# Segment sums of a chunked scan: a masked product per unit against one product of prefix sums and ones

## What was changed

For each sequence and each direction the rates of all chunks and heads are laid out in four groups of 32 columns. One accumulated pair of full-precision products gives their prefix sums (suffix sums for the backward direction), transposed: a row for each direction, chunk and head, four times over. ScalarE writes the rounded part, VectorE the rest with signs, so that `prefix` holds signed rounded parts and rests, beside ones. GpSimd spreads it by selection columns into `right` (four heads, with ones) and `left` (eight units), both rounded. A unit's segment sums are then one product of `left` of the unit and `right`, in one pass. Outside the triangle the exponents can be positive, so VectorE takes the minimum of the exponential and 1 as it multiplies by `gm`. The small sums of `mx_sums` are issued two at a time within one convolution instead of one at a time within two, and ScalarE's exponentials of them come before its second tap. Waits of the PSUM bank that the prefix product uses are added where it is used again (`l0_u`, `mx_squares`).

```diff
 TAPPED = (TAPS - 1) * DIRECT
 PLAIN = INNER + DIRECT * P
 
-IDENT, AFTER, BEFORE, UPTO, FROM, ONES = range(6)
+IDENT, AFTER, BEFORE, UPTO, FROM, ONES, SELECT = range(7)
 
 
 def shape_constants():
     k = np.arange(P)[:, None]
     j = np.arange(P)[None, :]
-    return np.stack([k == j, k > j, k < j, k <= j, k >= j, k + j >= 0], 1).astype(np.float32)
+    block, c, d, h = k // 32, k // 8 % NT, k // HEADS % 2, k % HEADS
+    select = np.zeros((P, P))
+    for u in range(STEPS):
+        select[:, u:u + 1] = (c == unit(u)[1]) & (d == unit(u)[0])
+    for q in range(HEADS):
+        select[:, STEPS + q:STEPS + q + 1] = h == q
+    select[:, STEPS + HEADS:STEPS + HEADS + 1] = np.array([1, -1, -1, 1])[block]
+    select[:, STEPS + HEADS + 1:STEPS + HEADS + 2] = np.array([0, 1, 0, -1])[block]
+    return np.stack([k == j, k > j, k < j, k <= j, k >= j, k + j >= 0, select], 1).astype(np.float32)
 
 
...
 
         x_all = sb("x_all", [P, TILES, D])
         logits = sb("logits", [P, TILES, E])
-        cst = sb("cst", [P, 6, P])
+        cst = sb("cst", [P, 7, P])
         ident, ones = cst[:, IDENT, :], cst[:, ONES, :]
+        of_unit, of_head = cst[:, SELECT, 0:STEPS], cst[:, SELECT, STEPS:STEPS + HEADS]
+        sign_hi, sign_cs = (cst[:, SELECT, STEPS + HEADS + n:STEPS + HEADS + n + 1] for n in range(2))
         wg = sb("wg", [P, 3, P])
         bg = sb("bg", [P, 3])
...
         dtr = sb("dtr", [P, NT, 2 * HEADS])
         dtc = sb("dtc", [P, NT, 2 * HEADS])
         dt = [sb(f"dt{q}", [P, NT, 2 * HEADS]) for q in range(2)]
-        adt = [sb(f"adt{q}", [P, NT, 2 * HEADS]) for q in range(2)]
+        adt = [sb(f"adt{q}", [P, 2, NT, NT, 2, HEADS]) for q in range(2)]
+        prefix_hi = sb("prefix_hi", [P, P], F32R)
+        prefix = sb("prefix", [P, 2, P])
+        left = [sb(f"left{q}", [P, STEPS, P], F32R) for q in range(2)]
+        right = [sb(f"right{q}", [P, HEADS, P], F32R) for q in range(2)]
 
         ea = [sb(f"ea{q}", [P, 6, NT, HEADS]) for q in range(2)]
         xdt = [sb(f"xdt{q}", [P, 2, NT, INNER]) for q in range(2)]
         xdd = sb("xdd", [P, 2, INNER])
         gm = sb("gm", [P, 2, NT, P])
-        seg = sb("seg", [P, 2, HEADS, P])
         mm_ = sb("mm_", [P, 2, HEADS, P])
         state = sb("state", [P, 2, INNER])
...
@@ -493,17 +509,26 @@
                                           cm[n % 2][:, d, c * P:(c + 1) * P], start=True, stop=True)
                 mm.then_inc(g_mm, 1)
 
-            def mx_sums(n, a):
+            def mx_prefix(n):
+
+                pe.wait_ge(dt_v, 5 * n + 5)
+                pe.wait_ge(ms_r, n - 1 if n > 1 else 1)
+                pe.wait_ge(y_r, min(n + 1, B))
+                pe.wait_ge(pf_r, 2 * n)
+                for d in range(2):
+                    nc.tensor.matmul(l0a_ps[:, P:2 * P], adt[n % 2][:, d, :, :, :, :].rearrange("p r c e h -> p (r c e h)"),
+                                          cst[:, (UPTO, FROM)[d], :], start=(d == 0), stop=(d == 1))
+
+            def mx_sums(n, q):
 
                 masks = (UPTO, FROM, ONES, ONES, AFTER, BEFORE)
-                if a == 0:
-                    pe.wait_ge(dt_v, 5 * n + 5)
-                    pe.wait_ge(ms_r, n - 1 if n > 1 else 1)
-                    pe.wait_ge(y_r, min(n + 1, B))
-                d = a % 2
-                mm = nc.tensor.matmul(l0a_ps[:, a * 16:(a + 1) * 16], cst[:, masks[a], :],
-                                      adt[n % 2][:, :, d * HEADS:(d + 1) * HEADS], start=True, stop=True)
-                if a == len(masks) - 1:
+                if q == 0:
+                    mx_prefix(n)
+                for a in (2 * q, 2 * q + 1):
+                    d = a % 2
+                    mm = nc.tensor.matmul(l0a_ps[:, a * 16:(a + 1) * 16], cst[:, masks[a], :],
+                                          adt[n % 2][:, d, 0, :, d, :], start=True, stop=True)
+                if q == 2:
                     mm.then_inc(ea_mm, 1)
 
...
@@ -511,10 +536,9 @@
                 nc.tensor.matmul(y_ps[ct][:], zero16[:, 0:P], zero16[:], start=True, stop=False, skip_group_check=True)
 
             def mx_segments(n, u):
-                d = unit(u)[0]
-                pe.wait_ge(seg_r, 8 * n + u + 1)
+                pe.wait_ge(sides_r, 3 * n + (2 if u < 2 else 3))
                 pe.wait_ge(m_r, 8 * n + u)
-                nc.tensor.matmul(seg_ps[:], cst[:, (AFTER, BEFORE)[d], :], seg[:, u % 2, :, :],
+                nc.tensor.matmul(seg_ps[:], left[n % 2][:, u, :], right[n % 2][:].rearrange("p h l -> p (h l)"),
                                  start=True, stop=True).then_inc(seg_mm, 1)
 
...
@@ -678,7 +703,7 @@
                     mx_shift(n, 3)
                 if conv:
                     mx_conv(c, 4, lambda q: mx_sums(c, q))
-                    mx_conv(c, 5, lambda q: mx_sums(c, 3 + q))
+                    mx_conv(c, 5)
                 if n == B - 1:
                     route_totals()
...
@@ -907,12 +932,22 @@
             def mx_rates(n):
                 q = n % 2
                 v.wait_ge(dt_s, 2 * n + 2)
-                v.tensor_tensor(dt[q][:], dtr[:], dtc[:], ALU.max).then_inc(dt_v, 2)
-                v.wait_ge(dt_v, 5 * n + 4)
+                v.tensor_tensor(dt[q][:], dtr[:], dtc[:], ALU.max).then_inc(dt_v, 1)
+                v.wait_ge(dt_v, 5 * n + 3)
                 v.wait_ge(ea_mm, n)
-                v.wait_ge(seg_r, 8 * (n - 1))
-                v.tensor_tensor(adt[q][:], dt[q][:], a_neg[:].unsqueeze(1).to_broadcast([P, NT, 8]),
-                                ALU.mult).then_inc(dt_v, 1)
+                for d in range(2):
+                    own = slice(d * HEADS, (d + 1) * HEADS)
+                    v.tensor_tensor(adt[q][:, d, :, :, d, :], dt[q][:, :, own].unsqueeze(1).to_broadcast([P, NT, NT, HEADS]),
+                                    a_neg[:, own].unsqueeze(1).unsqueeze(1).to_broadcast([P, NT, NT, HEADS]),
+                                    ALU.mult).then_inc(dt_v, 1)
+
+            def mx_prefix(n):
+                v.wait_ge(pf_hi, n + 1)
+                v.wait_ge(ea_r, n + 1)
+                v.wait_ge(sides_r, 3 * n)
+                for q, own in enumerate((slice(0, P // 2), slice(P // 2, P))):
+                    v.scalar_tensor_tensor(prefix[own, q, :], l0a_ps[own, P:2 * P], sign_cs[own],
+                                           prefix_hi[own, :].bitcast(F32), ALU.mult, ALU.add).then_inc(pf_r, 1)
 
             def heads(x):
...
@@ -964,8 +999,9 @@
                 v.wait_ge(dec_r, 8 * n + u + 1)
                 v.wait_ge(gm_r, 2 * n + 1 + d)
                 v.wait_ge(yd_mm, 8 * n + u - 1)
-                v.tensor_tensor(mm_[:, u % 2, :, :], seg_ps[:].rearrange("p (h l) -> p h l", h=HEADS),
-                                gm[:, d, c, :].unsqueeze(1).to_broadcast([P, HEADS, P]), ALU.mult).then_inc(m_r, 1)
+                v.scalar_tensor_tensor(mm_[:, u % 2, :, :], seg_ps[:].rearrange("p (h l) -> p h l", h=HEADS), 1.0,
+                                       gm[:, d, c, :].unsqueeze(1).to_broadcast([P, HEADS, P]),
+                                       ALU.min, ALU.mult).then_inc(m_r, 1)
 
             def mx_carried(n, u):
...
@@ -1095,6 +1131,8 @@
                     mx_state(n, 5)
                     ahead(6)
                     mx_decay(n, 6)
+                if conv:
+                    mx_prefix(c)
                 if l0:
                     l0_residual(l)
...
@@ -1480,6 +1518,11 @@
                     s.wait_ge(st_mm, 6 * n)
                 act(btm[:, k - 2, :, :].rearrange("p c n -> p (c n)"), ring_ps[k % 2][:], ACT.Copy).then_inc(tm_r, 1)
 
+            def mx_prefix(n):
+                s.wait_ge(ea_mm, n + 1)
+                s.wait_ge(pf_r, 2 * n)
+                act(prefix_hi[:], l0a_ps[:, P:2 * P], ACT.Copy, scale=sign_hi).then_inc(pf_hi, 1)
+
             def mx_sums(n):
                 s.wait_ge(ea_mm, n + 1)
...
@@ -1544,8 +1587,9 @@
 
                 if conv:
                     mx_tap(c, 0)
+                    mx_prefix(c)
+                    mx_sums(c)
                     mx_tap(c, 1)
-                    mx_sums(c)
                 if units:
                     mx_decay(n, 6)
...
@@ -1695,14 +1739,18 @@
                         g.wait_ge(sum_p, 4 * n + 2 + k)
                         g.tensor_tensor(rows, rows, pair[b][:, :, k, :], ALU.add).then_inc(sum_p, 1)
 
-            def mx_segments(n, u):
-                d, c, _ = unit(u)
-                g.wait_ge(dt_v, 5 * n + 5)
-                g.wait_ge(seg_mm, 8 * n + u - 1)
-                g.tensor_tensor(seg[:, u % 2, :, :],
-                                adt[n % 2][:, c, d * HEADS:(d + 1) * HEADS].unsqueeze(2).to_broadcast([P, HEADS, P]),
-                                cst[:, (UPTO, FROM)[d], :].unsqueeze(1).to_broadcast([P, HEADS, P]),
-                                ALU.mult).then_inc(seg_r, 1)
+            def mx_right(n):
+                g.wait_ge(pf_r, 2 * n + 1)
+                g.wait_ge(seg_mm, 8 * (n - 1))
```

(46 more changed lines are left out.)

## The computation

```python
def segsum_exp(a):      # exp(sum_{k=j+1..i} a[..., k]) for i >= j, else 0
    T = a.shape[-1]
    m1 = jnp.tril(jnp.ones((T, T), bool), -1)
    s = jnp.cumsum(jnp.where(m1, a[..., :, None], 0.0), axis=-2)
    m0 = jnp.tril(jnp.ones((T, T), bool))
    return jnp.where(m0, jnp.exp(jnp.where(m0, s, 0.0)), 0.0)
...
# b = 16 (8 sequences, each forward and flipped), c = 4 chunks of 128, h = 4 heads of 64
Lmat = segsum_exp(A)                     # A = -exp(A_log) * dt, dt > 0
Y_diag = jnp.einsum('bcln,bcsn,bhcls,bcshp->bclhp', C, B, Lmat, x)
```

## Baseline

| | before |
|---|---|
| median of 3 runs | 705.17 us (701.44 to 705.65) |
| the profiled execution's own time | 700.84 us |
| its span | 698.8 us |
| TensorE busy (weight loads apart) | 581.0 us, 83% |
| VectorE busy | 496.2 us, 71% |
| ScalarE busy | 347.4 us, 50% |
| GpSimd busy | 379.3 us, 54% |
| mean granted TensorE clock | 0.931 |

### Its profile

How to read it: one execution, slowest core, us unless ns; L and a number is a source line. 1 busy time by engine, 2 the same in 40 slices (tenths; PEclk the granted TensorE clock), 3 DMA queues, 4 the chain that set the end, 5 groups by cost and what they waited for, 6 DMA issues and landing times. The chain is left out here.

```text
span 698.8 us, 11626 instructions
## 1 busy us (share of the span) xinstructions
PE 581.0 (83%) x3097; PEld 398.3 (57%) x3098; DVE 496.2 (71%) x1235; ACT 347.4 (50%) x671; POOL 379.3 (54%) x465
## 2 busy tenths in 40 slices
PE   3059687899989999998998998899797999999910
PEld 1035564666757666666575766677466566666600
DVE  3747768787997898898799789857953444444447
ACT  3626664566466457456646645623411554545400
POOL 5614726741962783485196278256540467666734
PEclk9559799999999999999999999999998999999965
DMA  6300000000000010000000004100200222222155
GB/s 197 80 0 1 31 1 0 32 1 1 16 17 1 0 32 1 1 31 1 1 17 17 1 0 153 60 13 24 59 1 0 62 73 77 74 76 76 54 182 179
DMA packets 33646, 28.78 MB, mean 41 GB/s; under 512 B 7855, under 2 KB 30769, under 8 KB 33344
## 3 DMA queue, kind: packets, MB, share of 16 engines
q1 hardware_dynamic: 28992, 19.14, 9.6%
q0 software_dynamic: 4608, 9.07, 3.9%
HBM read 16.97 MB, written 11.75 MB: 41 GB/s over the span
## 5 line engine op out<-in xcount | busy, mean ns | idle before, releaser
L1702 POOL TENSOR_TENSOR seg<-adt,cst 128x512 f32<-128x512 f32 x64 | 73.8, 1156 | 69.2 <-PE bank L517 69.1
L459 PE MATMUL bank<-uT_hi,wc 128*128 128x512 f32 x256 | 88.0, 449 | 8.9 <-DVE w_in L959 5.7
L1809 POOL DMA_INDIRECT pairs<-zs,to_row x72 | 71.5, 993 | 28.5 <-issue 26.7
L1796 POOL DMA_INDIRECT slots<-xr,slot x64 | 65.4, 1022 | 17.4 <-issue 16.8
L1248 DVE TENSOR_TENSOR xqr<-magic,bank 128x256 f32<-128x256 f32 x72 | 30.3, 421 | 61.7 <-ACT magic L1598 60.7
L751 PE MATMUL bank<-work,xnT 128*128 x144 | 73.8, 594 | 0.0
L1492 ACT ACTIVATE bank<-bank 128x512 f32<-128x512 f32 x64 | 37.2, 581 | 71.6 <-PE bank L517 71.4
L517 PE MATMUL bank<-seg,cst 128*128 128x512 f32 x128 | 69.3, 624 | 0.0
L459 PEld LDWEIGHTS bank<-uT_hi,wc 128*128 128x128 f32 x256 | 49.5, 199 | 20.7 <-DVE w_in L959 6.3
L967 DVE TENSOR_TENSOR mm_<-bank,gm 128x512 f32<-128x512 f32 x64 | 43.9, 686 | 23.6 <-ACT bank L1492 23.6
L1598 ACT ACTIVATE magic<-bank 128x256 f32<-128x256 f32 x72 | 27.6, 383 | 56.6 <-PE bank L751 56.6
(11 more groups left out here) (237 smaller groups left out, 1497.8 us busy)
## 6 DMA issues: line engine op xcount, KB each, us to landing
xe<-slots SPq DMA_DIRECT2D x72, 66.0 KB, 1.8
x_all<-in_x SPq DMA_DIRECT2D x8, 256.0 KB, 5.6
work<-in_w SPq DMA_DIRECT2D x1, 2048.0 KB, 7.6
wc<-pairs SPq DMA_DIRECT2D x4, 512.0 KB, 5.5
out<-x_all SPq DMA_DIRECT2D x8, 256.0 KB, 2.6
pairs<-zs,to_row POOLq DMA_INDIRECT x72, 2.4
slots<-xr,slot POOLq DMA_INDIRECT x64, 2.3
work<-in_w SPq DMA_DIRECT2D x1, 1024.0 KB, 9.7
```

What stands on the lines that cost most here:

```text
L459: mm = nc.tensor.matmul(ps[:], one, u[:, first + k:first + k + S], start=(part == 0 and k == 0), stop=(part == 2 and k == len(w) - 1))
L1702: g.tensor_tensor(seg[:, u % 2, :, :], adt[n % 2][:, c, d * HEADS:(d + 1) * HEADS].unsqueeze(2).to_broadcast([P, HEADS, P]), cst[:, (UPTO, ...
L1796: g.indirect_dma_start(slots_d, bass.IndirectOffsetOnAxis(ap=slot[:, k, j:j + 1], axis=0), xr[:, j, :], None).then_inc(scattered, 16)
L1809: g.indirect_dma_start(pairs_d, bass.IndirectOffsetOnAxis(ap=to_row[:, n, :], axis=0), ye[:, n, :], None, bounds_check=B * S * TOP - 1, oo ...
```

## Timing with the edit

Change in run time: -0.9%.

The kernel with the change takes 697.86 us (median of 19 runs, 694.62 to 701.42) against 703.95 us before on the same chips: a ratio of 0.991 (95% interval 0.9891 to 0.9929). It is faster, by 0.9% where 4.4% were forecast, and outside the range.

A forecast was written before the change was run, and what follows sets the result against it. TensorE was taken as the bound: 6.8 us a round saved less 0.9 for prefix products, nearly 6 us, some 47 over eight rounds; two thirds seen, 31 us, gave 674 us, range 659 to 692.

The forecast's parts named there:

- TensorE bounds the rounds (busy 53.29 of 57 us): Rounds treating one sequence after another: TensorE is the bound, VectorE busy 48.96 us, nearly full with 51 us left a round.
- The segment product falls from 1.08 to 0.23 us on TensorE: Segment product of each of 64 units: one pass saves about 0.85 us a unit, 6.8 us a round of eight.
- The two prefix products that were added: TensorE, each round: two added full-precision products of 128 columns, put at 0.9 us together.
- Two thirds of TensorE's saving, 31 of 47 us, are seen: Eight rounds: of TensorE's saving of some 47 us, about 4 us a round shows, as TensorE begins waiting for VectorE.
- The prefix corrections cost VectorE little: VectorE: prefix corrections and the wider rates together add perhaps 0.8 us.
- The minimum costs nothing on VectorE: VectorE: minimum and multiplication replaces a multiplication of 686 ns, assumed about equal.
- VectorE is disturbed less as GpSimd does less: GpSimd swaps 64 masked products of 1156 ns for three larger a round, about half that time; VectorE may be disturbed less.
- The new chain (prefix product, copy, correction, the two sides that GpSimd spreads) might come late, 715 us: Rival: reaches TensorE's first segment and transposes late, 6 us or more each round; slower by over 1% given 0.04.

## Afterwards

### Why the prediction was wrong: two engines at the same limit

The main cause of the measured outcome: in a full round TensorE's order and VectorE's order, each with its waits, both took about 58 us. The change shortened TensorE's, VectorE's stayed as long, and the rounds stayed at 58.3 us. The gain of 6 us comes from the last two rounds, where VectorE has less to do (52.8 us against 55.5, 23.2 against 27.2). What shows it is a set of four times. Less VectorE work alone (four of the six tap operations of its direct convolutions cut to a column, 1.8 us a round) left the kernel before at 0.9968 of its time (interval 0.9933 to 1.0003); the change alone gave 0.991; both together gave 0.9783. In the five full rounds of the traces that is 290.3 us before, 289.4 with less VectorE work, 291.3 with the change and 284.3 with both. And 126 repeated segment products, which put about 29 us of TensorE work back into seven of the eight units of the rounds before the last two, cost nothing (696.55 us against 697.86).

- *TensorE bounds the rounds (busy 53.29 of 57 us).* True of the kernel before, and half the story. VectorE's 48.96 us of busy time were taken as the least that its part of a round can last, which left 8 us to gain. That is the step that failed: VectorE's waits were put at nothing. Its program stands in fixed order and also waits in every round, for results of TensorE and ScalarE. In the full round after that starts at 276.19 us it waits 1.68 us for the scan's last shifted product before the gate, 1.26 for a carried product behind two convolutions, and 1.43 for an exponential that itself waits for a table load on ScalarE. These and four shorter ones make 7.2 us; with 49.4 us of busy time and the short gaps between instructions the round of 58.3 us is full. Against the kernel before VectorE's busy time fell by 1.0 us a round (from 50.4) and its waits grew by 1.1 (from 6.2 to 7.3 us, the mean of three rounds). Why they grew is not shown. Two of these waits on VectorE's timeline:

```profile
287.75 0.69 DVE L1002 SCALAR_TENSOR_TENSOR mm_<-bank,gm 128x512 f32<-128x512 f32 x1 [1.43 <-ACT bank L1535]
...
302.22 0.42 DVE L1012 TENSOR_TENSOR yo<-bank,ea 128x256 f32<-128x256 f32 x1 [1.26 <-PE bank L573]
```

- *The segment product falls from 1.08 to 0.23 us on TensorE.* Mis-sized. The time from the product's start to the next instruction's went from 0.86 to 0.42 us at one place and from 0.95 to 1.03 us to mostly 0.51 at most others: 28 to 33 us for 64 units, not 54. The two records of the full-precision product overlap, so their sum is too long, and 0.23 us is the interval of equal products in a row, not of one alone between others. The two prefix products that were added take 0.6 us a round by their records; 0.9 was forecast. The Trainium skill, page "Perfetto Trace Analysis", section "Identifying the Most-Contended Engine", says that the busy share of products is not a good measure of how close TensorE is to its roofline, since they are pipelined. The records of the segment product, 1.08 us in sum where it holds TensorE for 0.86 to 1.03, agree that it is poor, here on the long side. The section also says to optimise the most-contended engine first, by occupancy, but to judge TensorE's headroom by other measures, of which one is its weight loads. Here TensorE was chosen by its busy share, 53.29 of 57 us, and that gave nothing in the full rounds; by its weight loads (36.76 us) VectorE (48.96 us) would have come first, and less VectorE work alone gave next to nothing either.
- *Two thirds of TensorE's saving, 31 of 47 us, are seen.* About 6 us were, of the 27 us by which TensorE's busy time fell. In the last two rounds most of TensorE's time counts: with 48 extra products there (11 us) the kernel took 707.21 us, 9 more than with the change alone.
- *The prefix corrections cost VectorE little.* Right in size and yet on the path: they take 0.7 us a round, and with them on one column, which takes 0.27 us away, a full round lasts 58.03 instead of 58.31 us and the kernel takes 694.39 us.
- *The minimum costs nothing on VectorE; VectorE is disturbed less as GpSimd does less.* The first is right: the multiplication with a minimum takes 685 ns (686 before). The second is half right. The gate's two multiplications, beside which a masked product of GpSimd ran in the kernel before, went from 2.13 to 1.28 us together. But GpSimd's new writes of `left` run beside VectorE's taps, which went from 4.80 to 5.23 us a round.
- *The new chain (prefix product, copy, correction, the two sides that GpSimd spreads) might come late, 715 us.* It did not: TensorE shows no wait for the sides, and the five full rounds together are longer by 1.0 us only.
- *TensorE's lower clock* was not thought of. It is no cause in the full rounds of the change, which last 58.3 us at a granted clock of 1.00 and of 0.97. But where the one-pass product alone was put into the kernel before, with the masked rates kept, the kernel was slower than before (714.12 us, 1.0115): three of its five full rounds, at mean clocks of 0.89 to 0.92, lasted about 62 us, and the two at 0.97 lasted 57.9 and 57.0. How much of the 1.2 us lost before the first full round is due to the clock stays open.

### What to carry to other kernels

Before costing a saving on the busiest engine, ask how long a stage would last if that engine were free: take the next engine's busy time plus the waits in its order that the change doesn't touch, not its busy time alone. Where two engines come out alike, a change to one is worth next to nothing until the other is relieved too, and a test that relieves the other one (some of its work left out, with and without the change) tells in two runs. Price a product by the time from its start to the next instruction's start in its own place.

### What was not expected of the hardware

- Less work on TensorE made a kernel slower (714.12 us, 1.0115 of the time before, with the one-pass product alone): just after a wait of 2.21 us the granted clock fell to 1.2 GHz for 3.4 us, and eight products took 3.49 us instead of 2.12; after a wait of 2.47 us later in that round it fell for 10.2 us. After a wait of 2.20 us in the next round it did not fall at that place. With 126 superfluous products in the kernel after, the clock stayed at 1.00 through its full rounds. The Trainium skill, page "TensorE: Matmul & The Clock Gate", part "The HAM clock gate", says that the lower clock is the default state and that activity lifts it; these traces agree, though why only one of two like waits was followed by a fall they do not show.
- Two VectorE multiplications of two operands in SBUF (128x512 each) took 2.13 us together beside a masked product of GpSimd, one of them 1.53 us, and 1.28 us without it (0.684 us each, overlapping). GpSimd's masked product beside them took 1.45 us, where most take 1.04. The Trainium skill, page "GPSIMD Engine Reference", section "Specifications", says that GpSimd shares its SBUF interfaces with VectorE and contends with instructions that read two SBUF inputs; these rows agree. VectorE's and GpSimd's timelines before, then VectorE's after:

```profile
275.41 2.13 DVE L1007 TENSOR_TENSOR yg<-skip,zs 128x512 f32<-128x512 f32 x2
...
275.54 1.45 POOL L1702 TENSOR_TENSOR seg<-adt,cst 128x512 f32<-128x512 f32 x1 [5.10 <-PE bank L517]
```

```profile
277.40 1.29 DVE L1043 TENSOR_TENSOR yg<-skip,zs 128x512 f32<-128x512 f32 x2
```
